# One core: down-projections one tile behind, expert numbers read in places 1 to 5, tiles from step 2 on

## Chip, cores and metric

The kernel runs on one core of a Trainium2 chip. The metric is the time of the device for one execution, in microseconds (us), the median over the runs.

## The reference, cut to what matters

```python
def reference(x, ...):                      # x: 32 x 256 x 128
    xn = _layernorm(x)
    s = _L0_attn_ref(xn, ...)               # gated linear attention, 16 heads, a scan over the 256 positions
    g = _silu(_L0_ffn_ref(xn, router_w, w1, w2))
    return x + s * g

def _L0_ffn_ref(x, router_w, w1, w2):       # 8 experts, each token takes 2
    tokens = x.reshape(-1, 128)
    topk_vals, topk_idx = top_k(tokens @ router_w.T, 2)
    weights = softmax(topk_vals)
    h = gelu(einsum('td,edf->etf', tokens, w1))
    out_all = einsum('etf,efd->etd', h, w2)
    return sum(weights * gathered(out_all, topk_idx))
```

The attention computes q, k, v and a decay from xn, runs `state = state * exp(log_gate) + k v`, reads it with q, normalizes per head, multiplies by `silu(xn Wg + bg)` and by Wo.

## The kernel before

The 8192 tokens are 16 blocks of 512 (4 tiles of 128). Each token has one of 28 pairs of experts. The first part (to about 90 us) normalizes, routes and scatters the tokens into a table in memory, `slots`, ordered by pair, so that each of 91 tiles of 128 rows (`SLOTS`; a few rows are padding) has one pair of experts. The rest is one long schedule that every engine writes out in the same shape: steps `k` from 0 to 14, each with eight places `e` from 0 to 7. There is no scheduler; each engine issues in the order that its loop gives and waits on semaphores.

In a step the attention of block k-1 and the projections of block k+1 are done: on TensorE `past_sums` (place 1), `states` (places 1 to 4, four 128x512 f32 matmuls), `cross` (3), `turn_go` (2), `project` (1, 2, 4, 5), `decay` (5), `out_proj` (7). On ScalarE place 6 holds the exponentials of the step: a table load (`preload_act_table_set`), `decay_exps`, `exponentials`, and a second table load that brings gelu back.

Between these, each place works on a tile of experts. `units(step, e, ahead)` gives the number of the tile that stands `ahead` places further on; before the change tiles fill all eight places from step `FIRST_STEP` = 3 on, so that tile 0 is in step 3, place 0, and tile 90 in step 14, place 2. For a tile u:
- SyncE loads it (`slot`, from line 269 on, a ring of 14), as soon as all tokens are scattered.
- `turn_slots` (L1208) transposes tiles in pairs on TensorE, three places ahead of the first of the pair, and VectorE's `keep_slots` splits them into two f16 parts.
- `read_experts` (L1217) reads the two expert numbers of the tile from SBUF into registers of TensorE's sequencer: two TENSOR_LOADs, each followed by a register operation and a check of the bounds. It stands one place ahead of the tile: in places 0, 6 and 7 between up- and down-projection, in places 2 to 5 behind the down-projection, in place 1 behind the state.
- `up` (L1221) is 12 f16 matmuls of 128 columns into one of two `h_ps`. It waits for the gelu two tiles before.
- ScalarE's `gelu` (L563) writes `h_act`.
- `down` (L1234) is four f32 matmuls of 128 columns (eight rows in the trace) into one of two `y_ps`; it waits for the tile's gelu, and for the mix two tiles before. It stands two places behind `up`.
- ScalarE `weigh_first`, VectorE `add_second` (same place as `down`), ScalarE `silu_tanh` (three behind), VectorE `silu_of` (four), and GpSimd `send_back` (L437, five places behind), which scatters the result to `mixed`.

After step 14 the last two blocks of attention are finished and x + s*g is summed and stored.

`add_bias`, `gate_tanh` and `gate_silu` form the attention's gate: before, the bias of block k+1 is added in step k, place 7 on GpSimd, the tanh is in place 2 and the silu in place 3 of the next step.

## Time and profile before

| | |
|---|---|
| median of 3 runs | 497.48 us (497.19 to 498.09) |
| the profiled execution | 496.19 us |
| its span in the trace | 494.3 us |
| TensorE busy | 364.4 us (74%) |
| VectorE, GpSimd, ScalarE busy | 350.1, 306.1, 277.3 us |
| chain that ended last | TensorE 53%, VectorE 15%, issue 14% |
| granted TensorE clock, mean | 0.941 |

Times of the trace count from the start of the span; the profiled execution took 1.9 us more than its span. "PE" is TensorE's matmuls, "PEld" its weight loads, "PEldq" rows are of its sequencer, which are not counted as busy. "issue" is idle time in which an engine waited for nothing that the profile shows. The granted clock is a share of 2.4 GHz. The end of a matmul in the trace is modelled, so starts are compared.

### The profile page before, as it was taken

Reading aid. Unit: us, or ns where it says so; the run is one execution under the profiler, and the core shown is the slowest. Engines: PE = TensorE matmul, PEld = TensorE weight load, DVE = VectorE, ACT = ScalarE, POOL = GpSimd, SP = SyncE. Lnnn points to the kernel's source line nnn. Section 1 sums busy time; section 2 is a strip of 40 time slices with the busy share of each in tenths; the row PEclk is TensorE's granted clock in tenths of the full one; section 3 lists DMA queues with packets and bytes.
Section 4 is the critical chain, followed back from the end, with each engine's and each line's share of the span. In section 5 each row is a group of like instructions: output and inputs, shape, how many; then the busy total and the mean of one; then the engine's idle time right before and its main releaser. Section 6 shows DMA issues by size and latency. Waiting matters only on the chain.

```text
span 494.3 us, 11449 instructions
## 1 busy us (share of the span) xinstructions
PE 364.4 (74%) x2909; PEld 272.8 (55%) x2909; DVE 350.1 (71%) x807; ACT 277.3 (56%) x608; POOL 306.1 (62%) x340
## 2 busy tenths in 40 slices
PE   0534245565789898989898989899898989875542
PEld 0423122222458676777777776777776767753222
DVE  7986878587676767768584858575767677474995
ACT  1565164424467656675758485747666665744342
POOL 5618877777062838475656648384838474667971
PEclk9999999586999999999999999999999999995875
DMA  5976111233210110212111111111011211011847
GB/s 148 262 210 111 44 44 55 83 114 113 54 33 23 29 50 28 56 31 56 31 53 34 52 33 50 39 41 51 28 56 29 56 28 33 18 34 56 294 124 216
DMA packets 49931, 35.82 MB, mean 72 GB/s; under 512 B 6681, under 2 KB 45345, under 8 KB 49873
## 3 DMA queue, kind: packets, MB, share of 16 engines
q1 hardware_dynamic: 44912, 24.83, 18.4%
q0 software_dynamic: 4960, 10.27, 6.7%
q8 instruction: 30, 0.49, 0.4%
q14 instruction: 29, 0.23, 0.2%
HBM read 16.93 MB, written 18.14 MB: 71 GB/s over the span
## 4 chain that ended last, share of the span: by engine, by line
PE 53%; DVE 15%; issue 14%; POOL 8%; ACT 7%; SPq 1%; DMA 1%; DVEq 0%; POOLq 0%; ACTq 0%
PE y_ps L1239 15%; PE state_ps L1169 10%; PE h_ps L1229 4%; POOL slots L419 3%; PE h_ps L1231 3%; PE h_ps L1230 3%; DVE qs L899 2%; PE misc_ps L1205 2%; PE misc_ps L1107 2%; ACT row L487 2%; PE misc_ps L1265 2%; PE misc_ps L1109 1%; PE misc_ps L1108 1%; PE turn_ps L1212 1%; PE misc_ps L1178 1%
## 5 line engine op out<-in xcount | busy, mean ns | idle before, releaser
L439 POOL DMA_INDIRECT mixed<-silu,slot x91 | 91.9, 1010 | 101.5 <-DVE silu L969 88.5
L1239 PE MATMUL y_ps<-w_sb,h_act 128*128 x728 | 102.7, 284 | 20.6 <-ACT h_act L566 9.5
L1239 PEld LDWEIGHTS y_ps<-w_sb,h_act 128*128 128x128 f32 x728 | 88.4, 191 | 28.0 <-issue 27.5
L959 DVE SCALAR_TENSOR_TENSOR mix<-y_ps,slot,ya 128x128 f32<-128x128 f32 x91 | 31.8, 349 | 76.0 <-ACT ya L571 75.8
L419 POOL DMA_INDIRECT slots<-row,place_u x64 | 64.5, 1007 | 30.8 <-issue 19.0
L1169 PE MATMUL state_ps<-kv,tri 128*128 128x512 f32 x120 | 68.2, 652 | 13.3 <-DVE qs L899 11.6
L566 ACT ACTIVATE h_act<-h_ps 128x512 f32<-128x512 f32 x91 | 54.4, 598 | 31.9 <-PE h_ps L1231 30.2
L506 ACT ACTIVATE proj<-misc_ps 128x448 f32<-128x448 f32 x64 | 34.5, 540 | 58.7 <-PE misc_ps L1109 58.7
L1229 PE MATMUL h_ps<-slot_t,w_hi 128*128 128x128 f16 x364 | 66.0, 219 | 1.5 <-issue 1.0
L1230 PE MATMUL h_ps<-slot_t,w_hi 128*128 128x128 f16 x364 | 65.9, 219 | 0.0
L1231 PE MATMUL h_ps<-slot_t,w_lo 128*128 128x128 f16 x364 | 65.9, 219 | 0.0
L302 POOL TENSOR_TENSOR kv<-k_dec,proj 128x512 f32<-128x512 f32 x56 | 61.5, 1103 | 1.3 <-PE h_ps L1169 0.7
L899 DVE TENSOR_TENSOR qs<-state_ps,q_dec 128x512 f32<-128x512 f32 x58 | 39.7, 684 | 18.3 <-PE state_ps L1169 12.8
L571 ACT ACTIVATE ya<-y_ps,slot 128x128 f32<-128x128 f32 x91 | 33.4, 367 | 28.9 <-PE y_ps L1239 28.7
L907 DVE TENSOR_REDUCE o<-qs 128x128 f32<-128x512 f32 x60 | 41.2, 686 | 2.0
L487 ACT ACTIVATE row<-xs,shift,rstd 128x128 f32<-128x128 f32 x56 | 22.6, 481 | 33.6 <-DVE shift L734 33.6
L1229 PEld LDWEIGHTS h_ps<-slot_t,w_hi 128*128 x364 | 36.5, 100 | 5.8 <-issue 4.5
L1230 PEld LDWEIGHTS h_ps<-slot_t,w_hi 128*128 x364 | 35.6, 98 | 5.4 <-issue 3.6
L969 DVE SCALAR_TENSOR_TENSOR silu<-mix_t,mix 128x256 f32<-128x256 f32 (+1 forms) x46 | 38.3, 832 | 0.0
L1231 PEld LDWEIGHTS h_ps<-slot_t,w_lo 128*128 x364 | 35.6, 98 | 0.0
L1169 PEld LDWEIGHTS state_ps<-kv,tri 128*128 128x128 f32 x120 | 21.1, 207 | 21.8 <-issue 20.8
L309 POOL TENSOR_TENSOR k_dec<-proj,e_neg 128x256 f32<-128x256 f32 x14 | 10.1, 722 | 33.7 <-ACT span_dec L515 22.0
(269 smaller groups left out, 801.8 us busy)
## 6 DMA issues: line engine op xcount, KB each, us to landing
slot<-slots SPq DMA_DIRECT2D x91, 65.5 KB, 1.8
xs<-in_L_attn_inputs_dram SPq DMA_DIRECT2D x32, 128.0 KB, 2.7
out_dram<-xs SPq DMA_DIRECT2D x32, 128.0 KB, 2.0
slots<-pad SPq DMA_DIRECT2D x55, 65.5 KB
back<-mixed SPq DMA_DIRECT2D x7, 256.0 KB, 2.9
mixed<-silu,slot POOLq DMA_INDIRECT x91, 2.3
w_raw<-in_L_ffn_w_dram SPq DMA_DIRECT2D x1, 1024.0 KB, 7.4
w_sb<-in_L_ffn_w_dram SPq DMA_DIRECT2D x2, 512.0 KB, 9.1
```

The lines of the kernel that those rows point to most:

```text
L302: eng.tensor_tensor(kv[i][:, :].rearrange("p (h v k) -> p h v k", h=HEADS, v=DV), kk, vv, ALU.mult).then_inc(kv_done, 1)
L419: pool.indirect_dma_start(slots[:, :], bass.IndirectOffsetOnAxis(place_u[:, t:t + 1], 0), row[:, t, :], None).then_inc(sent[t // TILES], 16)
L439: pool.indirect_dma_start(mixed[:, :], bass.IndirectOffsetOnAxis(slot[u % RING][:, TOKEN:TOKEN + 1].bitcast(U32), 0), silu[u // 2 % SILU][ ...
L566: act.activation(h_act[u % 3][:, :], h_ps[u % 2][:, :], ACT.Gelu).then_inc(gelu_done, 1)
L899: dve.tensor_tensor(qs[i % 2][:, :].rearrange("p (h v k) -> p h v k", h=HEADS, v=DV), bank[:, :].rearrange("p (h v k) -> p h v k", h=HEADS ...
L907: dve.tensor_reduce(o_of(b)[:, i, :].rearrange("p (h v) -> p h v", h=HEADS), qs[i % 2][:, :].rearrange("p (h v k) -> p h v k", h=HEADS, v= ...
L969: dve.scalar_tensor_tensor(out=silu[v % SILU][:, 0:n, :], in0=mix_t[v % 2][:, 0:n, :], scalar=1.0, in1=mix[v % 2][:, 0:n, :], op0=ALU.add, ...
L1169: pe.matmul(bank[:, :], tri[:, :], kv[i][:, :], start=True, stop=True).then_inc(state_done, 1)
L1229: pe.matmul(dst, w1_hi[f][:, w], xh, start=True, stop=False)
L1230: pe.matmul(dst, w1_hi[f][:, w], xl, start=False, stop=False)
L1231: m = pe.matmul(dst, w1_lo[f][:, w], xh, start=False, stop=True)
L1239: m = pe.matmul(y_ps[u % 2][:, i * P:(i + 1) * P], h_act[u % 3][:, (2 * i + f) * P:(2 * i + f + 1) * P], w2_sb[f][:, bass.ds(experts[u][i] ...
```

## The change

It does these things:
- Tiles begin in step 2, place 4. Four places are left free of a tile: place 7 of steps 4, 7, 10 and 13 (`FREE_PLACES`), so that tile 90 stays in step 14, place 2.
- `down` stands one place behind `up`; all that follows it is one place sooner, to `send_back` (four places behind).
- `read_experts` stands in places 1 to 5 alone: behind the down-projection in 2 to 5, behind the state in 1 to 4, eight in a step.
- `gate_tanh` goes to place 5 and `gate_silu` to place 6 of steps 1 to 13; GpSimd's `add_bias` to place 4 of the block's own step; the biases of blocks 0, 1, 2 and 15 are VectorE's.

```diff
@@ -39,9 +39,8 @@
 RING = 14
 SILU = 5
 PADS = NC + RING + 4
-FIRST_STEP = 3
+FIRST_STEP, FIRST_PLACE = 2, 4
 LENT = 2
-UNITS = 8
 GROUPS = 4
 GT = NT // GROUPS
 GB = GT // TILES
@@ -196,8 +195,12 @@
 
         PROJ_SLOTS = (1, 2, 4, 5)
         STATE_SLOTS = (1, 2, 3, 4)
+
+        READ_BEHIND_DOWN, READ_BEHIND_STATE = {2: 1, 3: 2, 4: 3, 5: 4}, {1: 1, 2: 2, 3: 3, 4: 4}
         PAIRS_OF_SLOTS = (SLOTS + 1) // 2
         CONSTS = 44
+
+        FREE_PLACES = [8 * (step - FIRST_STEP) + 7 - FIRST_PLACE for step in (4, 7, 10, 13)]
 
         def wait(eng, s, value):
             if value > 0:
@@ -205,9 +208,16 @@
 
         def units(step, e, ahead):
 
-            at = 8 * (step - FIRST_STEP) + e + ahead
-            u = UNITS * (at // 8) + at % 8
-            return u if at % 8 < UNITS and 0 <= u < SLOTS else None
+            at = 8 * (step - FIRST_STEP) + e - FIRST_PLACE + ahead
+            u = at - sum(p < at for p in FREE_PLACES)
+            return u if at not in FREE_PLACES and 0 <= u < SLOTS else None
+
+        def pair_to_turn(step, e):
+
+            if step == FIRST_STEP and e < FIRST_PLACE:
+                return None
+            u = units(step, e, 3)
+            return u // 2 if u is not None and u % 2 == 0 else None
 
         def last_of_pair(v):
             return min(2 * v + 2, SLOTS)
@@ -442,23 +451,21 @@
             pool.wait_ge(w_small, 16 * 9)
             for k in range(FAR + 1):
                 for e in range(8):
-                    u = units(k, e, -5)
+                    u = units(k, e, -4)
                     if u is not None:
                         send_back(u)
+                    if LENT < k and e == (4 if k < FAR else 0):
+                        add_bias(pool, k)
                     if LENT <= k - 1 < blocks and e < 2:
                         outer(pool, k - 1, 2 + e)
                     if LENT <= k - 1 < FAR - 1 and e == 7:
                         gate_out(pool, k - 1)
-                    if k == FAR and e == 6:
-                        add_bias(pool, k + 1)
                     if LENT <= k < blocks and e == 6:
                         key_decay(pool, k)
                         query_decay(pool, k)
                         outer(pool, k, 0)
                     if LENT <= k < blocks and e == 7:
                         outer(pool, k, 1)
-                    if LENT <= k < FAR and e == 7:
-                        add_bias(pool, k + 1)
 
 
             outer(pool, FAR, 2)
@@ -586,14 +593,14 @@
                 for e in range(8):
                     if units(k, e, 0) is not None:
                         gelu(units(k, e, 0))
-                    u = units(k, e, -3)
+                    u = units(k, e, -2)
                     if u is not None and (u % 2 == 1 or u == SLOTS - 1) and e == 6:
                         silu_tanh(u // 2)
                     if e == 6 and k < FAR:
                         act.preload_act_table_set("natural_log_exp_and_others")
-                    if units(k, e, -2) is not None:
-                        weigh_first(units(k, e, -2))
-                    u = units(k, e, -3)
+                    if units(k, e, -1) is not None:
+                        weigh_first(units(k, e, -1))
+                    u = units(k, e, -2)
                     if u is not None and (u % 2 == 1 or u == SLOTS - 1) and e != 6:
                         silu_tanh(u // 2)
                     if 1 <= k and e == 1:
@@ -606,10 +613,12 @@
                         keep_attn(k - 2, misc_ps[1])
                     if k == 1 and e == 0:
                         gate_tanh(0)
-                    if 1 <= k and e == 2:
+                    if k == FAR and e == 2:
                         gate_tanh(k)
                     if e in PROJ_SLOTS:
                         copy_proj(k + 1, PROJ_SLOTS.index(e))
+                    if 1 <= k < FAR and e == 5:
+                        gate_tanh(k)
                     if e == 6:
                         if k == FAR:
                             gate_tanh(k + 1)
@@ -1022,18 +1031,21 @@
 
             for k in range(FAR + 1):
                 for e in range(8):
-                    u = units(k, e, 3)
-                    if u is not None and u % 2 == 0:
-                        keep_slots(u // 2)
-                    if units(k, e, -2) is not None:
-                        add_second(units(k, e, -2))
-                    u = units(k, e, -4)
+                    if k == FIRST_STEP and e == FIRST_PLACE:
+                        keep_slots(0)
+                    if pair_to_turn(k, e) is not None:
+                        keep_slots(pair_to_turn(k, e))
+                    if 1 <= k < FAR and e == 6:
+                        negative_abs(k + 1)
+                        gate_silu(k)
+                    if units(k, e, -1) is not None:
+                        add_second(units(k, e, -1))
+                    u = units(k, e, -3)
                     if u is not None and (u % 2 == 1 or u == SLOTS - 1):
                         silu_of(u // 2)
-                    if 1 <= k < FAR and e == 6:
-                        negative_abs(k + 1)
                     if k == FAR and e == 5:
                         negative_abs(k + 1)
+                        add_bias(dve, k + 1)
                     if 1 <= k and e == 5:
                         head_var(k - 1)
                     if lent(k - 1) and e < 2:
@@ -1050,18 +1062,20 @@
                         log_gate(k)
                     if k == 1 and e == 0:
                         gate_silu(0)
-                    if 1 <= k <= LENT and e == 0:
+                    if k == 0 and e == 0:
+                        add_bias(dve, 0)
+                    if 1 <= k <= LENT and e == 2:
                         add_bias(dve, k)
-                    if 1 <= k and e == 3:
+                    if k == FAR and e == 3:
                         gate_silu(k)
+                    if k == FIRST_STEP and e == FIRST_PLACE:
+                        keep_slots(1)
                     if lent(k) and e == 6:
                         key_decay(dve, k)
                         query_decay(dve, k)
                         outer(dve, k, 0)
                     if lent(k) and e == 7:
                         outer(dve, k, 1)
-                    if k == 0 and e == 7:
-                        add_bias(dve, 0)
                     if k == FAR and e == 7:
                         log_gate(k + 1)
                     if 1 <= k and e == 7:
@@ -1267,27 +1281,29 @@
 
             def step(k):
                 for e in range(8):
-                    if k == FIRST_STEP - 1 and e == 5:
+                    starts = k == FIRST_STEP and e == FIRST_PLACE
+                    if k == FIRST_STEP and e == 1:
                         pe.wait_ge(table_done, 1)
                         pe.wait_ge(w1_split, 2)
                         pe.wait_ge(w2_loaded, 16 * FH)
-                    u = units(k, e, 3)
-                    if u is not None and u % 2 == 0 and e != 1:
-                        turn_slots(u // 2)
-                    if units(k, e, 0) is not None:
+                    if starts:
+                        turn_slots(0)
+                    v = pair_to_turn(k, e)
+                    if v is not None and e != 1:
+                        turn_slots(v)
+                    if units(k, e, 0) is not None and not starts:
                         up(units(k, e, 0))
-                    u = units(k, 1, 3)
-                    if u is not None and u % 2 == 0 and e == 0:
-
-                        turn_slots(u // 2)
+                    v = pair_to_turn(k, 1)
+                    if v is not None and e == 0:
+
+                        turn_slots(v)
                     if 2 <= k and e == 7:
                         out_proj(k - 2, misc_ps[1])
-                    if units(k, e, 1) is not None and e in (0, 6, 7):
-                        read_experts(units(k, e, 1))
-                    if units(k, e, -2) is not None:
-                        down(units(k, e, -2))
-                    if units(k, e, 1) is not None and e in (2, 3, 4, 5):
-                        read_experts(units(k, e, 1))
+                    if units(k, e, -1) is not None:
+                        down(units(k, e, -1))
+
+                    if e in READ_BEHIND_DOWN and units(k, e, READ_BEHIND_DOWN[e]) is not None:
+                        read_experts(units(k, e, READ_BEHIND_DOWN[e]))
                     if 1 <= k and e == 1:
                         past_sums(k - 1, misc_ps[1])
                     if 1 <= k and e == 3:
@@ -1295,14 +1311,17 @@
                     if 1 <= k and e in STATE_SLOTS:
                         n = STATE_SLOTS.index(e)
                         states(k - 1, n, state_ps, 4 * (k - 1) + n)
-                    if units(k, e, 1) is not None and e == 1:
-                        read_experts(units(k, e, 1))
+                    if e in READ_BEHIND_STATE and units(k, e, READ_BEHIND_STATE[e]) is not None:
+                        read_experts(units(k, e, READ_BEHIND_STATE[e]))
                     if 2 <= k and e == 2:
                         turn_go(k - 2, misc_ps[0])
                     if e in PROJ_SLOTS:
                         project(k + 1, PROJ_SLOTS.index(e))
                     if e == 5:
                         decay(k)
+                    if starts:
+                        up(0)
+                        turn_slots(1)
 
             for b in range(GB):
                 turn_x(b)
```

What this does to the order on TensorE, at place 0 of a step. Before, behind the last matmuls of the up-projection (L1229 to L1231; L1212 is the turn, L1218 the reading, L1239 the down-projection, its ISA row a register operation that carries the wait):

```order
L1231 REGISTER_ALU
L1231 MATMUL h_ps<-slot_t,w_lo 128x128
L1212 MATMUL turn_ps<-ident,slot 128x128 [waits slot_loaded4,slot_t_done]
L1212 MATMUL turn_ps<-ident,slot 128x128 [waits slot_loaded5]
L1218 TENSOR_LOAD expert_at
L1218 ISA x2
L1218 TENSOR_LOAD expert_at
L1218 ISA x2
L1239 ISA [waits mix_done,gelu_done]
L1239 MATMUL y_ps<-w_sb,h_act 128x128
```

Now (line numbers are 14 higher):

```order
L1245 REGISTER_ALU
L1245 MATMUL h_ps<-slot_t,w_lo 128x128
L1226 MATMUL turn_ps<-ident,slot 128x128 [waits slot_loaded6,slot_t_done]
L1226 MATMUL turn_ps<-ident,slot 128x128 [waits slot_loaded7]
L1253 ISA [waits mix_done,gelu_done]
L1253 MATMUL y_ps<-w_sb,h_act 128x128
L1253 REGISTER_ALU
```

The reading is gone from between turn and down-projection, and the down-projection is that of the tile of place 7, not of place 6.

TensorE at place 2, from the end of the down-projection to the step's `turn_go` (L1251). Before:

```order
L1239 MATMUL y_ps<-w_sb,h_act 128x128
L1218 TENSOR_LOAD expert_at
L1218 ISA x2
L1218 TENSOR_LOAD expert_at
L1218 ISA x2
L1169 MATMUL state_ps<-kv,tri 128x512 [waits qs_done,kv_done]
L1251 MATMUL misc_ps<-ident,go 128x128 [waits go_t_done,proj_copied,go_done]
```

Now:

```order
L1253 MATMUL y_ps<-w_sb,h_act 128x128
L1232 TENSOR_LOAD expert_at
L1232 ISA x2
L1232 TENSOR_LOAD expert_at
L1232 ISA x2
L1183 MATMUL state_ps<-kv,tri 128x512 [waits qs_done,kv_done]
L1232 TENSOR_LOAD expert_at
L1232 ISA x2
L1232 TENSOR_LOAD expert_at
L1232 ISA x2
L1265 MATMUL misc_ps<-ident,go 128x128 [waits go_t_done,proj_copied,go_done]
```

A second reading stands behind the state; places 3 and 4 have two as well, places 1 and 5 one.

## Rows read from the trace of the kernel before

**Rows 1.** the page: busy us of each engine, share of the span
```profile
PE 364.4 (74%) x2909; PEld 272.8 (55%) x2909; DVE 350.1 (71%) x807; ACT 277.3 (56%) x608; POOL 306.1 (62%) x340
```

**Rows 2.** by stretch: busy PE, PEld, DVE, ACT, POOL; clock, DMA share, GB/s
```profile
113.60:136.00 22.40, 14.78 (x60) 7.71 (x60) 15.18 (x29) 10.68 (x24) 8.27 (x10) 0.77 0.29 81
...
268.00:294.40 26.40, 24.05 (x214) 19.50 (x215) 18.15 (x37) 17.34 (x40) 16.17 (x16) 1.00 0.15 42
```

**Rows 3.** who waited for whom on TensorE, 160 to 420 us (total, times, longest)
```profile
PE y_ps L1239 <- ACT h_act L566: 8.4, 8, 1.2
PE y_ps L1239 <- issue: 7.7, 19, 0.6
```

**Rows 4.** TensorE in order of time, one step from place 0 (start, us, line)
```profile
267.95 1.15 PE L1239 MATMUL y_ps<-w_sb,h_act 128*128 x8 [1.11 <-ACT h_act L566]
...
269.62 1.15 PE L1239 MATMUL y_ps<-w_sb,h_act 128*128 x8
...
285.06 0.35 PE L1107 MATMUL misc_ps<-wall_hi,xt 128*128 128x448 f16 x1
...
287.72 1.15 PE L1239 MATMUL y_ps<-w_sb,h_act 128*128 x8 [0.46 <-issue]
...
291.12 1.15 PE L1239 MATMUL y_ps<-w_sb,h_act 128*128 x8 [0.42 <-issue]
...
294.21 0.59 PE L1239 MATMUL y_ps<-w_sb,h_act 128*128 x3 [1.04 <-DVE mix L959]
```

**Rows 5.** TensorE's sequencer, one reading: ns min/median/max, first to last start
```profile
L1218 PEldq TENSOR_LOAD <-expert_at x2: 303/304/305, 289.5 to 290.2; - x2
...
L204 PEldq EVENT_SEMAPHORE  x2: 51/51/51, 289.4 to 290.9; - x2
```

**Rows 6.** its waits ahead of a down-projection, an up-projection, a turn
```profile
L204 PEldq EVENT_SEMAPHORE  x2: 51/51/51, 290.9 to 291.5; - x2
...
L204 PEldq EVENT_SEMAPHORE  x2: 51/51/51, 291.5 to 292.5; - x2
```

**Rows 7.** ScalarE in order of time, places 6 to 0
```profile
287.29 0.60 ACT L566 ACTIVATE h_act<-h_ps 128x512 f32<-128x512 f32 x1 [0.71 <-PE h_ps L1231]
287.78 0.41 ACT L578 ACTIVATE mix_t<-mix 128x256 f32<-128x256 f32 x1
288.21 1.28 ACT L593 ACT_TABLE_LOAD   x1
...
292.95 0.60 ACT L566 ACTIVATE h_act<-h_ps 128x512 f32<-128x512 f32 x1
...
294.17 0.61 ACT L566 ACTIVATE h_act<-h_ps 128x512 f32<-128x512 f32 x1
```

**Rows 8.** ScalarE, the gelu of place 6 in step 13
```profile
419.30 0.60 ACT L566 ACTIVATE h_act<-h_ps 128x512 f32<-128x512 f32 x1 [0.71 <-PE h_ps L1231]
```

**Rows 9.** step 2: TensorE; SyncE's first tile loads, us to landing last
```profile
116.26 0.69 PE L1196 MATMUL misc_ps<-proj,k_dec 128*64 128x128 f32 x4 [2.74 <-DVE q_dec L319]
...
128.84 1.10 PE L1169 MATMUL state_ps<-kv,tri 128*128 128x512 f32 x2 [0.93 <-DVE qs L899]
...
132.68 0.59 PE L1178 MATMUL misc_ps<-log_g,decay_sum 128*128 128x256 f32 x2
...
126.03 13.50 SPq L272 DMA_DIRECT2D slot<-slots  x13
...
slot<-slots SPq DMA_DIRECT2D x91, 65.5 KB, 1.8
```

**Rows 10.** end of step 14: GpSimd's and VectorE's rows on block 15
```profile
444.83 1.27 POOL L325 TENSOR_TENSOR proj<-proj,bg_all 128x512 f32<-128x512 f32 x1
...
443.47 0.43 DVE L750 SCALAR_TENSOR_TENSOR kg_neg<-proj 128x256 f32<-128x256 f32 x1 [1.15 <-ACT proj L506]
```

**Rows 11.** TensorE in step 14, first state and a late idle stretch
```profile
429.35 1.02 PE L1169 MATMUL state_ps<-kv,tri 128*128 128x512 f32 x2
...
442.13 0.35 PE L1107 MATMUL misc_ps<-wall_hi,xt 128*128 128x448 f16 x1 [1.76 <-DVE o L891]
```

More of the change, by code:

```diff
@@ L231, in gla_moe_kernel @@
         ROUTE = 33
-        LAST_UNIT_STEP = FIRST_STEP + (SLOTS + UNITS - 1) // UNITS - 1
         block = ctx.enter_context(nc.Block())
```

## Prediction

> **What bounds the kernel now.** I read the page first: TensorE is busy 364.4 us, 74% of the span, more than any other engine [rows 1]. Then the busy times by stretch: from step 4 to step 13 every step of eight tiles takes about 26.3 us, with 24.05 of 26.40 us busy and the full clock in the one shown, while step 2, which has no tiles, is busy 14.78 of 22.40 us [rows 2]. So the tile steps are TensorE's, and step 2 has room. The waits on TensorE between 160 and 420 us are nearly all ahead of the down-projection: 8.4 + 7.7 = 16.1 us under the two largest names, for some ten steps [rows 3].
>
> What those waits are is the point on which all depends. In the timeline of step 8 three down-projections start late, at 267.95 (1.11 us idle), 287.72 (0.46) and 291.12 (0.42), 1.99 us in all [rows 4]; these are the three places (0, 6, 7) in which the expert numbers are read between up- and down-projection. Two of them are called "issue", one is put down to the gelu or, a step later, to VectorE's mix, though neither is what that down-projection waits for (its gelu ran 6.9 us before). So look at the sequencer. One reading of two numbers: its first load starts at 289.5, the instruction behind it at 290.9 [rows 5]. A down-projection holds the sequencer from 290.9 to 291.5, an up-projection with its register arithmetic from 291.5 to 292.5 [rows 6]. Finer, from down-projection starts: up, down, turn and reading take 294.21 - 291.12 = 3.09 us; without turn and reading 269.62 - 267.95 = 1.67 us [rows 4]. I take **reading 1.33, up 1.04, down 0.58, turn 0.13** (sum 3.08). Eight tiles take 8 x (1.33 + 1.04 + 0.58) = 23.6 us of sequencer, and the attention's waits and turns come on top, 1.8 us in the piece of the next check and some 0.4 outside it: about 25.8 of the 26.26 us that a step lasts (267.95 to 294.21). The array looks busy, but its instruction sequencer has next to no spare time anywhere in the step. Check on one piece: from 267.95 to 285.06 (17.11 us [rows 4]) it issues 5 readings, 5 ups and 6 downs, 6.65 + 5.2 + 3.5 = 15.3 us, which leaves 1.8 us for the attention's waits and the turns. The readings behind states and down-projections show no idle array; they still use up the sequencer's time.
>
> **The change, part by part.** *Readings moved.* All eight stay, and 1.33 us each. Three leave places 6, 7 and 0 (4.0 us) and come into places 1 to 5. These had no spare sequencer time, so the piece from the down-projection of place 0 to the fourth projection grows to 17.11 + 3 x 1.33 = 21.1 us. Bounds: 17.1 if the array covers them all, 21.4 at the longest reading that the 0.1 us of [rows 5] allow.
>
> *Down-projection one tile behind.* Now the one at place 0 needs the gelu of place 7. ScalarE runs that 5.66 us after the gelu of place 6 (287.29 to 292.95), behind two table loads and the exponentials [rows 7]. Today the three readings fill this time, and this gelu is used two places later. Now TensorE has, after the up-projection of place 6, two downs, two ups, a turn and the output projection: 2 x 1.67 and about 1 for the output projection, 4.3 us of array (of sequencer 2 x 1.62 and the turn's and output's waits, 3.6); then it waits. The sequencer stands at that wait, so nothing behind it is issued. From the gelu of place 6: 5.66 + 0.60 (gelu) + 0.15 (to start; the down-projection at 291.12 starts 0.2 after the sequencer's wait at 290.9 [rows 4, 6]) = 6.4 us. In half the steps the silu's tanh (0.43, 287.78 to 288.21) falls out of place 6, since the free places turn the parity.
>
> A full step is then 21.1 + 2.23 (projection at 285.06 to gelu at 287.29 [rows 4, 7]) + 6.4 = 29.7 us, or 29.3 without the tanh: **29.5 against 26.26, 3.2 us more**. The Trainium skill says in "Perfetto Trace Analysis", Sequencer Loop, that engine instructions are pushed into a queue and wait there, and that a control instruction executes at the sequencer; by that only the second kind costs what I charge, and the trace agrees: the four output matmuls pass between 289.4 and 289.5 [rows 5].
>
> *Free places.* Steps 4, 7, 10 and 13 have seven tiles. Each saves one reading (1.33). In the first three, place 0 of the next step has no down-projection; the first that can wait is at place 1, for a gelu that ScalarE starts about 0.7 us after the end of its batch (294.17 - 292.95 = 1.22, less some 0.5 for the gelu that is gone [rows 7]) (5.66 + 0.73 + 0.75 = 7.1), and 21.1 - 1.67 = 19.4 us follow: 28.8 us, 0.7 less than 29.5. Together 4 x 1.33 + 3 x 0.7 = 7.4 us.
>
> *Begin in step 2.* My landmark is the gelu of place 6. Slots are loaded from 126.03 on, 13 in 13.5 us [rows 9], so the second tile is issued at 127.1 and lands at 129.2 (1.8 us to landing and 0.3 of issue), 0.4 us behind the start of the third state at 128.84, which stands behind the first turn. Then behind the third state: two readings, up 0, turns, up 1, down 0 and a reading ahead of the decay: 129.4 + 1.33 + 0.2 + 1.04 + 0.3 + 1.04 + 0.58 + 1.33 = 135.3 for the last projection, where the decay behind it started at 132.68; landmark 135.3 + 2.2 = 137.5 (to 139 if slots or VectorE's split are late). With eleven steps: 137.5 + 11 x 29.5 - 7.4 = 454.6. Before it is 419.30 [rows 8]. **Plus 35.3 us.**
>
> *Gates and biases moved.* ScalarE's tanh goes from place 2 to 5, behind the last copy and ahead of the gelu of place 6; up-projection 6 ends only 0.8 us or more after it, so it is hidden (0.3 us a step if not). GpSimd's bias add from place 7 to 4: VectorE and GpSimd have 8 to 10 us idle in a step [rows 2]. Nothing. At the end the bias of block 15 goes from GpSimd, where it ended at 446.10, to VectorE right behind the row at 443.47, some 1.6 us sooner [rows 10]. And step 14 starts lighter: from the landmark to the first state took 429.35 - 419.30 = 10.05 us [rows 8, 11], now 7.1 + 1.0 (down) + 0.5 = 8.6. **Minus 3 us** (bounds 0 and 5).
>
> **Sum.** The profiled execution took 496.19 us (span 494.3): 496.2 + 35.3 - 3 = 528.5. The median of the runs is 1.3 us above that execution, so **529.5 us** in round numbers.
>
> **Rivals.** *A, faster: a stall that isn't there.* If the place-0 wait were hidden, the sequencer's work alone would count: 137.5 + 11 x 26.26 - 4 x (1.33 + 1.04 + 0.58) = 414.6, 4.7 under 419.30, minus 3: 488.5. This decides from 0.7 us of stall a step downward (7.7 / 11); I get 6.4 where 3.6 are covered. It would need ScalarE's batch to shrink by half. 0.05. *B, faster: readings free behind long matmuls.* For it speaks that the readings of places 1 to 5 show no idle array today. All 1.99 us of ten steps go, and four tiles' array time (4 x 1.67 = 6.7) moves into step 2's idle, 4.9 of which come back there: 496.2 - 19.9 - 1.8 - 3 = 471.5. Against it: the sum of the sequencer's pieces fills the step. "TensorE: Matmul & The Clock Gate" of the Trainium skill gives TensorE a queue 64 deep; were readings covered by such a lead, this rival would hold. 0.05. *C, slower but less:* the array keeps a lead that swallows half of the added readings (2 us a step): 528.5 - 22 = 507. The down-projection at 285.06 less 0.95 shows such a lead of under 1 us. 0.12. *D, slower still: the clock.* TensorE will stand about 2.1 us in each step. An idle of 2.74 us ahead of 116.26 was followed by rows at the lower level (mean 0.77 in that stretch), one of 1.76 us ahead of 442.13 was not [rows 2, 9, 11]. If it falls to 1.2 GHz for a third of each step, 6 us of array time double, and half shows: 33 us more, 562. 0.08.
>
> **How the numbers follow.** Forecast 0.70, own range 518 to 541 (reading 1.28 to 1.4, free places, landmark, tail). A 0.05, B 0.05, C 0.12, D 0.08. The range reaches down through C and leaves out A, B and most of D: 504 to 545. Under 0.2% (1 us) a measurement of this kernel cannot tell from no change; hardly any case ends there: faster 0.10, same 0.02, slower 0.88.
>
> **What the new profile would show.** Steps of 29 to 30 us, those behind free places about 1 us less; TensorE's idle at place 0 put down to gelu, some 2 us, in seven or eight steps, and none at places 6 and 7; the gelu of place 7 still 5.2 to 5.7 us behind that of place 6; sequencer readings only between place 1 and place 5, 1.3 us each, with small idle gaps of the array between them; the last tile's gelu near 466 instead of 431.6. I am wrong if place 0 starts without wait, or if places 1 to 5 keep to 17 us.

## The result and the profile after

The changed kernel takes **535.75 us** (median of 4 runs, 534.85 to 536.42) against 497.78 us (497.19 to 499.64): 1.0755 times the time before, 95% interval 1.072 to 1.0789, so 38 us slower. Ratios, here and below, compare the fast executions of both kernels alone, while medians are over all (one of the 4 of the kernel with paired loads is slow). The profiled execution took 535.21 us, its span is 533.2 us. The forecast was 529.5 us, with a range of 504 to 545 us.

The page, busy us of each engine [rows 1]:

```profile
PE 380.5 (71%) x2909; PEld 275.9 (52%) x2909; DVE 355.1 (67%) x808; ACT 278.3 (52%) x608; POOL 307.7 (58%) x339
```

By stretch, from the gelu of place 6 to the next one, from step 2 to 8 with one left out, and under them the 6.5 us behind a stall of TensorE (busy us of PE, PEld, DVE, ACT, POOL, then clock, DMA share, GB/s) [rows 2]:

```profile
142.45:171.38 28.93, 24.80 (x215) 19.23 (x215) 18.14 (x37) 17.19 (x38) 12.84 (x13) 1.00 0.11 29
171.38:199.39 28.01, 24.75 (x215) 19.20 (x215) 19.23 (x35) 17.19 (x38) 16.34 (x16) 1.00 0.15 39
199.39:229.06 29.67, 24.56 (x195) 18.14 (x195) 18.53 (x34) 16.07 (x36) 15.81 (x16) 0.94 0.12 33
...
258.41:287.38 28.97, 25.73 (x213) 20.56 (x213) 16.87 (x38) 17.34 (x38) 15.99 (x17) 0.94 0.13 36
287.38:316.44 29.06, 24.95 (x195) 18.34 (x195) 17.40 (x35) 16.38 (x36) 15.59 (x15) 0.94 0.13 36
```

```profile
264.50:271.00 6.50, 6.46 (x40) 5.31 (x41) 3.85 (x10) 3.06 (x8) 5.12 (x5) 0.74 0.09 28
```

A step lasts 29 us where it lasted 26.3, and the array has hardly more to do in it. The waits on TensorE from 160 to 420 us (total, times, longest) [rows 3]:

```profile
PE y_ps L1253 <- ACT h_act L573: 16.4, 9, 2.6
PE misc_ps L1121 <- issue: 8.0, 15, 0.7
PE state_ps L1183 <- issue: 4.2, 8, 0.7
PE misc_ps L1219 <- issue: 3.3, 9, 0.5
```

The wait ahead of the down-projection (y_ps) was spread over places 0, 6 and 7 under three names; now it is once a step, for the gelu (at place 0, or at place 1 behind a free place), and the "issue" waits have gone over to projections, states and the cross product, where the readings now stand. One such wait, in TensorE's timeline of step 7 (places 0 and 1) and in ScalarE's of places 6 to 0 (start, us, line) [rows 4, 7]:

```profile
264.54 1.44 PE L1253 MATMUL y_ps<-w_sb,h_act 128*128 x8 [1.82 <-ACT h_act L573]
...
267.06 1.89 PE L1253 MATMUL y_ps<-w_sb,h_act 128*128 x8
```

```profile
258.41 0.60 ACT L573 ACTIVATE h_act<-h_ps 128x512 f32<-128x512 f32 x1 [0.65 <-PE h_ps L1245]
...
259.33 1.28 ACT L600 ACT_TABLE_LOAD   x1
...
262.52 1.28 ACT L628 ACT_TABLE_LOAD   x1
263.81 0.60 ACT L573 ACTIVATE h_act<-h_ps 128x512 f32<-128x512 f32 x1
```

The gelu of place 7 starts 5.40 us behind that of place 6 (5.10 in the steps where the silu's tanh is not in place 6; 5.66 in the kernel before); the down-projection at place 0 starts 0.73 us behind it, TensorE having stood 1.82 us. Behind the stall the same down-projections take 1.44 and 1.89 us in place of 1.15, and the stretch has a granted clock of 0.74: part of it ran at the lower level of 1.2 GHz.

### The profile page after: what moved, and what is told of

It is laid out like the page before. It is cut to its first block, busy times and chain, and to the rows that moved or that the text cites. A ratio compares the mean times of both kernels' runs of the same rounds, so it can differ in the third digit from the quotient of the medians.

```text
span 533.2 us, 11449 instructions
## 1 busy us (share of the span) xinstructions
PE 380.5 (71%) x2909; PEld 275.9 (52%) x2909; DVE 355.1 (67%) x808; ACT 278.3 (52%) x608; POOL 307.7 (58%) x339
## 4 chain that ended last, share of the span: by engine, by line
PE 45%; issue 14%; ACT 9%; POOL 4%; DVE 3%; DMA 1%; SPq 0%; ACTq 0%; DVEq 0%; POOLq 0%
PE y_ps L1253 12%; PE state_ps L1183 9%; PE h_ps L1243 3%; PE h_ps L1245 3%; PE h_ps L1244 3%; ACT L628 3%; PE misc_ps L1121 2%; DVE silu L978 2%; PE misc_ps L1122 2%; PE misc_ps L1123 2%; PE misc_ps L1219 2%; PE turn_ps L1226 1%; ACT h_act L573 1%; PE misc_ps L1265 1%; PE misc_ps L1192 1%
## 5 line engine op out<-in xcount | busy, mean ns | idle before, releaser
L448 POOL DMA_INDIRECT mixed<-silu,slot x91 | 93.2, 1024 | 133.8 <-DVE silu L978 122.7
L1253 PE MATMUL y_ps<-w_sb,h_act 128*128 x728 | 104.3, 287 | 22.3 <-ACT h_act L573 22.3
L1253 PEld LDWEIGHTS y_ps<-w_sb,h_act 128*128 128x128 f32 x728 | 90.4, 195 | 27.0 <-issue 24.6
L428 POOL DMA_INDIRECT slots<-row,place_u x64 | 65.9, 1029 | 30.8 <-issue 19.0
L1183 PE MATMUL state_ps<-kv,tri 128*128 128x512 f32 x120 | 73.1, 695 | 14.0 <-DVE qs L908 7.6
L1243 PE MATMUL h_ps<-slot_t,w_hi 128*128 128x128 f16 x364 | 69.2, 223 | 0.8 <-issue 0.2
L1244 PE MATMUL h_ps<-slot_t,w_hi 128*128 128x128 f16 x364 | 68.9, 222 | 0.0
L1245 PE MATMUL h_ps<-slot_t,w_lo 128*128 128x128 f16 x364 | 68.8, 222 | 0.0
L578 ACT ACTIVATE ya<-y_ps,slot 128x128 f32<-128x128 f32 x91 | 33.5, 368 | 28.0 <-PE y_ps L1253 27.6
L978 DVE SCALAR_TENSOR_TENSOR silu<-mix_t,mix 128x256 f32<-128x256 f32 (+1 forms) x46 | 40.3, 875 | 0.1
L494 ACT ACTIVATE row<-xs,shift,rstd 128x128 f32<-128x128 f32 x56 | 22.6, 481 | 34.1 <-DVE shift L743 34.1
L1121 PE MATMUL misc_ps<-wall_hi,xt 128*128 128x448 f16 x64 | 25.1, 393 | 13.6 <-issue 10.1
L1183 PEld LDWEIGHTS state_ps<-kv,tri 128*128 128x128 f32 x120 | 22.2, 218 | 20.8 <-issue 19.7
```

Source lines behind the costliest of these rows:

```text
L428: pool.indirect_dma_start(slots[:, :], bass.IndirectOffsetOnAxis(place_u[:, t:t + 1], 0), row[:, t, :], None).then_inc(sent[t // TILES], 16)
L448: pool.indirect_dma_start(mixed[:, :], bass.IndirectOffsetOnAxis(slot[u % RING][:, TOKEN:TOKEN + 1].bitcast(U32), 0), silu[u // 2 % SILU][ ...
L978: dve.scalar_tensor_tensor(out=silu[v % SILU][:, 0:n, :], in0=mix_t[v % 2][:, 0:n, :], scalar=1.0, in1=mix[v % 2][:, 0:n, :], op0=ALU.add, ...
L1183: pe.matmul(bank[:, :], tri[:, :], kv[i][:, :], start=True, stop=True).then_inc(state_done, 1)
L1243: pe.matmul(dst, w1_hi[f][:, w], xh, start=True, stop=False)
L1244: pe.matmul(dst, w1_hi[f][:, w], xl, start=False, stop=False)
```

## Experiments

The prediction's theory: TensorE's sequencer sets the pace, a reading costs it 1.33 us anywhere, and the three readings taken out of places 6, 7 and 0 open a stall there for the gelu of place 7. Ratios are to the kernel before, run beside, with their 95% intervals. Steps are the mean distance of the gelus of place 6 from step 3 to step 13; by that measure the kernel before has 26.37 us and the changed one 29.02 us.

**Only the readings put back** (the changed kernel; the other two parts stay):

```diff
+if units(k, e, 1) is not None and e in (0, 6, 7):
+    read_experts(units(k, e, 1))
 if units(k, e, -1) is not None:
     down(units(k, e, -1))
-if e in READ_BEHIND_DOWN ...:
-    read_experts(units(k, e, READ_BEHIND_DOWN[e]))
+if units(k, e, 1) is not None and e in (2, 3, 4, 5):
+    read_experts(units(k, e, 1))
...
```

> The changed kernel with its readings of the expert numbers put back one place ahead of their use (one in each place); the down-projection stays one place behind, the start stays four places sooner. Theory 1 (TensorE's sequencer sets the pace; the stall at place 0 comes from the three readings taken out of places 6, 7 and 0, which had filled the 6.4 us that the gelu of place 7 needs): steps go back from 29.0 us to 26.3 us, no idle time at place 0 put down to the gelu, and the whole is 142.4 (gelu of place 6 in step 2) + 319.1 - 11 x 2.7 + 71.6 = about 503 us, or less where the moved readings also cost in places 1 to 5; by the sum of before's own eleven intervals (290 less 8 for the free places) it is 496. So 490 to 504 us. Theory 2 (the down-projection one place behind costs by itself, whatever the readings do): the step stays at 28.5 us or more and the time stays above 525 us.

Measured: 503.98 us, ratio 1.0109 (1.0056 to 1.0163), step 26.17 us. Of the 38 us the readings' place is some 32. Theory 1 holds, at its upper end. It had no waits for the gelu left, and there are some (7.2 us between 160 and 450 us, 6 times). Where a name could mislead, the distances of the gelus of place 6 decide: the three steps behind a free place still have their first down-projection at place 1, 6.87 us behind the gelu of place 6, at a granted clock of 0.93, and last 26.01, 25.73 and 25.91 us. That is some 0.4 us less than the mean of the others (26.3), though a tile less takes 2.95 us off the sequencer. In these steps ScalarE's batch and the lower clock behind it set the pace, not the sequencer.

**Only the readings moved, and only the down-projection moved** (the kernel before). The first takes the two dictionaries of the change, the second turns -2 into -1 ahead of `down`, `weigh_first` and `add_second` and the offsets behind them likewise.

> The kernel before, with only the readings moved to places 1 to 5; the down-projection stays two places behind. Theory 1: the sequencer's whole work per step is unchanged, and the down that needs the gelu of place 7 now stands at place 1, behind one up and one down more, so that at most 1.2 us of a stall is left at place 1: step 26.3 to 27.5 us, time 498 to 511 us, likeliest 508. Theory 2 (the lag costs by itself): 497 us, as before. Theory 3 (the moved readings cost by themselves, their gaps in places 1 to 5 being the whole +2.7 us a step): step 29 us, time 527 us or more.

> The kernel before, with only the down-projection (and what follows it on ScalarE, VectorE and GpSimd) one place behind the up-projection; readings and start as before. Theory 1: the sequencer's work between the gelu of place 6 and the down of place 0 is some 7.6 us, above the 6.4 us that the gelu of place 7 needs, so no stall: 495 to 498 us. Theory 2 (the lag costs by itself): a stall of 2 us at place 0 of each step, time 520 us or more. Theory 3 (the moved readings alone cost): 497 us.

Measured: readings alone 538.36 us, ratio 1.0808 (1.0754 to 1.0863), step 30.07 us; down-projection alone 498.95 us, ratio 1.0019 (0.9991 to 1.0046), step 26.56 us. The latter is 1 us above its forecast. So the lag costs nothing by itself, and **theory 1 as I had worded it fell for the readings**: they cost as much with a lag of two places, where I had given 1.2 us a step at most. The time is that of theory 3; whether its reason holds too is the question of the window below. ScalarE's and TensorE's timelines of the kernel with the readings alone, around one gelu of place 7, say why:

```profile
279.75 0.60 ACT L567 ACTIVATE h_act<-h_ps 128x512 f32<-128x512 f32 x1 [0.92 <-PE h_ps L1232]
280.67 1.28 ACT L594 ACT_TABLE_LOAD   x1
284.11 1.28 ACT L620 ACT_TABLE_LOAD   x1
285.41 0.60 ACT L567 ACTIVATE h_act<-h_ps 128x512 f32<-128x512 f32 x1
```

```profile
286.24 0.23 PE L1230 MATMUL h_ps<-slot_t,w_hi 128*128 128x128 f16 x1 [0.99 <-ACT h_act L567]
```

The instruction that waits is the *up*-projection of place 1. It writes into the one of two h_ps buffers that the gelu of place 7 reads (`gelu_done >= u - 1`). I had looked at the down-projection alone. With a lag of two the up at place 1 meets the same gelu that with a lag of one the down at place 0 meets: 6.5 us behind the gelu of place 6 here, 6.1 in the step shown of the changed kernel, and places 1 to 6 then follow with all eight readings. Beside it TensorE waits 1.3 us a step at the second state product for VectorE; more on that below.

**One reading more**, used by nothing:

```diff
+if FIRST_STEP <= k and e == 3:
+    pe.value_load(expert_at[0:1, 0:1], min_val=0, max_val=P * (EXPERTS - 1))
+    pe.value_load(expert_at[0:1, P:P + 1], min_val=0, max_val=P * (EXPERTS - 1))
```

> The kernel before, with one reading more (both numbers loaded again from a fixed place and never used) in each of steps 3 to 14, behind the state product of place 3. Theory 1 (the sequencer sets the pace, and a reading costs it 1.33 us anywhere): 12 x 1.33 = 16 us more, 513 us; step 27.6 us in place of 26.3. Rival (TensorE's array is the bound and a reading hides behind a long matmul that is queued ahead of it): 497 to 500 us.

Measured: 512.52 us, ratio 1.0278 (1.0217 to 1.034), step 27.81 us: 1.4 us a step for a reading placed behind a 128x512 state product. Forecast were 513 us and 27.6. Theory 1 holds, and rival B of the prediction (readings free behind long matmuls) is refuted for this place.

**The window taken away.** If the stall is ScalarE's batch between the gelus of places 6 and 7, a shorter batch must free the changed kernel, its readings left where they are. Both table loads go; the exponentials and logarithms between them, not shown in the cut, become tanh of the same tiles, so this kernel leaves that part of the reference out, and only its time counts:

```diff
-if e == 6 and k < FAR:
-    act.preload_act_table_set("natural_log_exp_and_others")
...
-if k < FAR:
-    act.preload_act_table_set("gelu_and_others")
```

> The changed kernel with ScalarE's two table loads (1.28 us each) left out of every step but the last: the exponentials and logarithms between them are computed as tanh of the same tiles, so this part of the reference is not computed and only the time is of use. In the changed kernel's trace TensorE's sequencer reaches the down-projection of place 0 at 292.2 us, 4.9 us behind the gelu of place 6, and goes on at 294.2 us when the gelu of place 7 is done. Theory 1 (what the readings in places 6, 7 and 0 had filled is this window of ScalarE's): without the table loads that gelu is done 3.8 us behind the gelu of place 6, before the sequencer comes, so 1.9 us or somewhat more go out of each of 11 steps: step 27.1 us (26.3 to 27.4), 513 us (505 to 517). Rival (the readings in places 1 to 5 cost by where they stand, waits there included, and the wait at place 0 only takes up what would be lost anyway): step 28.5 us or more, 529 us or more.

Measured: 505.04 us, ratio 1.0166 (1.0102 to 1.0231), step 26.36 us; forecast were 513 us (505 to 517) and 27.1 (26.3 to 27.4), so it gave more than expected. The gelu of place 7 now starts 2.73 us behind that of place 6, in the timeline of ScalarE:

```profile
250.13 0.60 ACT L575 ACTIVATE h_act<-h_ps 128x512 f32<-128x512 f32 x1 [0.66 <-PE h_ps L1245]
...
252.86 0.58 ACT L575 ACTIVATE h_act<-h_ps 128x512 f32<-128x512 f32 x1
```

and of the 16.4 us that TensorE waited for it 0.5 are left (160 to 420 us), though "issue" ahead of the projections is no smaller than before:

```profile
PE y_ps L1253 <- ACT h_act L575: 0.5, 2, 0.3
```

By TensorE's down-projections the end of the stall comes 1.95 us sooner in the mean of the ten steps, as forecast (1.9). The other 0.7 of 2.66 us lie behind it, where the granted clock is now 1.00 in every step. So both halves of the theory stand: the readings in places 1 to 5 cost because places 6, 7 and 0 cannot give their time back while ScalarE holds the gelu. What is not shown is the other control, the kernel before without the table loads; that its step would stay at 26.4 us is argued from the sequencer's sum.

**The third part, and the fourth.** Both moves in the kernel before, without early start and without the moved gates and biases; then the changed kernel without its early start and free places (`FIRST_STEP, FIRST_PLACE = 3, 0`, an empty `FREE_PLACES`); then the moved gates and biases alone. Part of that move is VectorE's `negative_abs` of the next block, which goes ahead of `add_second` in place 6:

> The kernel before with both moves (the down-projection one place behind, the readings in places 1 to 5) and without the third: tiles begin at place 0 of step 3, as before. It stands to the changed kernel by the early start alone. Theory 1 (the readings' move gives each full step 29.5 us or so, and the early start costs by itself, since step 2 then carries tiles behind a first turn that waits for its slots, and the four free places give back less): gelu of place 6 of step 3 at 155.8 us, ten steps of 29.5 us, last part 74 us: 525 us profiled, 522 to 530 us, thus 6 to 13 us faster than the changed kernel. Rival (the early start pays for itself, four tiles fewer behind step 3): 536 us or more.

> The changed kernel without its early start and its four free places (tiles begin at place 0 of step 3); lag, readings and the moved gates and biases are kept. Theory 1 (the moved gates and biases give a step 1 us or so, which is why the changed kernel's step is 29.0 us and that of the kernel before with both moves 30.5): step 29 to 29.7 us, time 527 to 536 us, and the early start is worth little either way. Theory 2 (the four free places are what shortens the changed kernel's steps, and the moved gates and biases cost and give nothing, as predicted): step 30.5 us, 543 to 547 us.

> The kernel before with only the gates and biases moved as the change moves them (GpSimd's addition of the bias from place 7 to place 4 of the next step, ScalarE's tanh of the gate from place 2 to place 5, VectorE's product behind it from place 3 to place 6). Theory 1 (the sequencer sets the step, whatever GpSimd and VectorE do): 495 to 499 us, step 26.3 us. Rival (VectorE's stalls beside GpSimd's element-wise work stand on the path, 3.4 us of them in nine steps): up to 4 us less, 493 to 495 us.

Measured: 544.93 us, ratio 1.0946 (1.089 to 1.1001), step 30.51 us; 526.74 us, ratio 1.0573 (1.0526 to 1.062), step 29.22 us; 494.33 us, ratio 0.9931 (0.9904 to 0.9957), step 26.36 us.

Against the first of them theory 1 was wrong by 20 us (525 forecast, 545.2 profiled). Some 10 of them are its ten steps (30.5 us for 29.5), some 9 its first landmark, which I had left at 155.8 us although step 3 has moved readings too: 164.5 us here, 159.0 with the readings alone. The second came out 0.3 us below its range. The third, at 494.33 us, lies in its rival's range of time, but with theory 1's step: what it gives, some 0.7%, stands in the tail alone (60.3 us from the last gelu to the end of the span, 62.7 before).

Once the readings are moved, the gates and biases are worth 1.3 us a step, 30.51 to 29.22. Of this 0.3 us is the clock: seven of the ten steps without them have a granted clock of 0.94, and the three at 1.00 last 30.24 us. The remainder is 1.0 us. ScalarE's batch in the first and in the second kernel shows where most of it comes from:

```profile
319.64 0.42 ACT L534 ACTIVATE kg_neg<-kg_neg 128x256 f32<-128x256 f32 x1 [0.48 <-DVE kg_neg L751]
```

```profile
312.06 0.43 ACT L538 ACTIVATE kg_neg<-kg_neg 128x256 f32<-128x256 f32 x1
```

Without the move the exponential waits 0.48 us for VectorE's `negative_abs`. With it the wait is gone, the gelu of place 7 starts 5.10 us behind that of place 6 in place of 5.69, and TensorE stands 1.29 us in place of 1.80.

The **early start costs**: 1.0755 against 1.0573, some 9 us. By the two traces the gelu of place 6 in step 3 comes at 171.38 in place of 163.13 us (+8.3), and the ten steps behind it, four of them a reading shorter and three a place, take 290.2 in place of 292.2 us (-2.0); the last part takes 0.8 us more. A free place saves a reading and two projections, but the step behind it still waits for ScalarE's batch, now at place 1.

**Cheap readings.** By the rows of one reading a number's load is 0.30 us of 0.65; the remainder is the run-time check of its range. Without it, and then with one load for both registers, which the table's own range of 0 to 15 times 128 allows:

```diff
-experts[u] = [pe.value_load(expert_at[0:1, i * P + u:i * P + u + 1], min_val=0, max_val=P * (EXPERTS - 1))
-              for i in range(2)]
+pair = expert_at[0:1, 0:2 * P].rearrange("p (i u) -> p i u", i=2)[:, :, u:u + 1].rearrange("p i u -> p (i u)")
+experts[u] = nc.values_load_multi_w_load_instructions(pair, engines=[mybir.EngineType.PE], min_val=0, max_val=P * (EXPERTS - 1),
+    skip_runtime_bounds_check_because="the kernel's own table: 128 times 0 to 15")[1]
```

> The kernel before with readings of two instructions where six were: the two numbers are loaded without the check of their range (which is 0 to 15 by the table's making). By the rows of one reading a number takes 0.65 us of the sequencer, of which the load is 0.30 us. Theory 1 (the sequencer sets the step): it loses up to 8 x 2 x 0.3 = 5 us of 26.3 us, and the array's 24 to 25 us of work are the next bound: step 24.2 to 25.2 us, ten steps and the start and end with them some 12 to 22 us less: 475 to 486 us. Rival (the array is the bound already and the sequencer runs ahead of it): 494 to 498 us.

> The kernel before with each reading as one instruction: one load fills both registers, without the check. Theory 1: the reading falls from 1.33 us of the sequencer to 0.3 to 0.65 us; with the array as the next bound this gives no more than the kernel without the check does, within 3 us: 473 to 485 us. Were the load's time per number (0.65 us for two), it would be equal to it to within 1 us. Rival (array-bound): 494 to 498 us.

> The changed kernel, all three moves kept, with each reading as one load of both numbers. Theory 1 (the moved readings' sequencer time is what the changed kernel lost): places 1 to 5 lose 8 x 0.7 to 8 x 1.0 us = 5.6 to 8 us of their 22 us and are then the array's; the array still stands some 2 us a step for the gelu of place 7: step 25 to 26.5 us, time 485 to 500 us, so some 40 us faster than the changed kernel but not clearly faster than the kernel before. Theory 2 (the down-projection one place behind, or the clock, is what was lost): it stays above 520 us.

Measured: 493.38 us, ratio 0.9918 (0.9851 to 0.9985); 491.46 us, ratio 0.9857 (0.9798 to 0.9916); and in the changed kernel 493.5 us, ratio 0.9922 (0.9873 to 0.9971). The first two came out between their forecasts (475 to 486 and 473 to 485 us) and the rival's 494 to 498: there is another bound just beneath the sequencer's. Both have a step of 25.87 us, in each of the ten the same to 0.02 us, though one load of two numbers takes 0.53 us and two loads some 0.60 (sequencer's instructions of the paired reading, 280 to 310 us):

```profile
L1219 PEldq TENSOR_LOAD <-expert_at x10: 521/526/559, 279.6 to 308.1; - x10
```

A step that ignores the sequencer's share is set by something else. The changed kernel answers to theory 1: the same cheap load takes 8.3% of before's time out of it (1.0755 to 0.9922, some 41 us), so what the readings cost there was sequencer time (all eight are cheaper in it, not only the three that moved). In the kernel with paired loads and nothing else, VectorE and GpSimd in order of time in places 1 and 2, and TensorE's second state product:

```profile
292.72 3.18 DVE L969 SCALAR_TENSOR_TENSOR silu<-mix_t,mix 128x256 f32<-128x256 f32 x1
295.82 0.47 DVE L884 SCALAR_TENSOR_TENSOR past<-misc_ps,span_dec,same_head 128x256 f32<-128x256 f32 x1
296.22 0.67 DVE L899 TENSOR_TENSOR qs<-state_ps,q_dec 128x512 f32<-128x512 f32 x1
```

```profile
292.08 1.28 POOL L332 TENSOR_TENSOR go<-o_n,gate 128x512 f32<-128x512 f32 x1
293.31 1.07 POOL L302 TENSOR_TENSOR kv<-k_dec,proj 128x512 f32<-128x512 f32 x1
294.34 1.27 POOL L325 TENSOR_TENSOR proj<-proj,bg_all 128x512 f32<-128x512 f32 x1
```

```profile
297.04 1.10 PE L1169 MATMUL state_ps<-kv,tri 128*128 128x512 f32 x2 [1.35 <-DVE qs L899]
```

VectorE's silu, 0.41 us elsewhere, lasts 3.18 us: it ends 0.3 us behind the last of three element-wise operations that GpSimd runs back to back. Behind it the chain goes past, qs, state product, and TensorE stands 1.35 us. Of VectorE and GpSimd the Trainium skill says in "SBUF — State Buffer", Who interferes with whom, that a VectorE operation with two inputs in SBUF contends with a GpSimd operation that reads SBUF, over ports that one of them locks and the other waits for. The trace agrees, and shows more: the silu ends only behind the last of three operations, so it pays for the queue of element-wise work that GpSimd has. That the ports are the cause is the page's; the runs show that the silu's length follows the queue. The third of the three is the bias that the change moves to place 4. So, both together:

> The kernel before with the moved gates and biases and each reading as one load of both numbers; lag of two places, start as before. With the readings of one load alone the step was 25.87 us to the hundredth in each, and TensorE stood 1.3 us a step at the second state product for VectorE, whose silu took 3.2 us in place of 0.4 while GpSimd ran three element-wise operations, the addition of the bias among them. Theory 1 (with the sequencer relieved that chain sets the step, and the moved bias takes 1.3 us out of it): step 24.6 to 25.2 us, time 477 to 486 us, the fastest of all. Rival (the chain's length is that of the gelu of place 7, held by ScalarE's two table loads, and is left as it was): step 25.9 us, 491 us.

Measured: **474.0 us, ratio 0.9523 (0.949 to 0.9557)**, faster than both kernels, step 24.38 us, both a little below the forecast (477 to 486 us, 24.6 to 25.2). VectorE and GpSimd at the same place, and the whole step by stretch:

```profile
284.13 1.94 DVE L969 SCALAR_TENSOR_TENSOR silu<-mix_t,mix 128x256 f32<-128x256 f32 x1
```

```profile
283.49 1.27 POOL L332 TENSOR_TENSOR go<-o_n,gate 128x512 f32<-128x512 f32 x1
284.71 1.07 POOL L302 TENSOR_TENSOR kv<-k_dec,proj 128x512 f32<-128x512 f32 x1
```

```profile
275.01:299.39 24.38, 23.76 (x215) 19.34 (x215) 17.67 (x37) 16.99 (x38) 16.32 (x17) 1.00 0.17 46
```

The silu is 1.24 us shorter, the bias that left took 1.27, and the step is 1.49 us shorter; the gelu of place 7, 0.26 us sooner (5.40 us behind that of place 6 in place of 5.66), accounts for the rest. TensorE is busy 23.76 of 24.38 us, but even here the up-projection of place 1 waits for that gelu in each of the ten steps, 4.6 us in all from 160 to 420 us. So the step starts from ScalarE's batch and is not shown to be the array's alone.

## Why the prediction was right, point by point

Beside the profiled execution's 535.21 us stands a sum of 528.5 us.

- **What bounds the kernel** (the sequencer, 1.33 us a reading): right. One reading more costs 1.4 us a step, cheap readings give 41 us back in the changed kernel. In the kernel before they give 6 us only: what I had not seen is that another chain lies at 25.87 us, 0.5 us beneath the sequencer's 26.37: ScalarE's batch, VectorE's late silu, the second state product.
- **Readings moved**: from the down-projection of place 0 to the next gelu of place 6 I had 21.1 + 2.2 = 23.3 us; the trace has 264.54 to 287.38 = 22.84.
- **The stall at place 0**: 6.4 us behind the gelu of place 6 forecast, 6.13 measured, with 1.82 us idle where I had put 2.1. The mechanism was right for the changed kernel, but "down-projection one tile behind" was named as its cause, and that is not so: without the lag the up-projection of place 1 waits for the same gelu, and a step costs 3.7 us more (30.07) where both moves cost 4.1 (30.51), each without the moved gates. What matters is the readings' place.
- **Full step**: 29.5 forecast; 29.2 in the kernel without free places. Part of that is luck. Without the moved gates and biases, which the sum put at nothing, both moves give 30.2 us at full clock. There the stall ends 6.42 us behind the gelu of place 6, as forecast, but VectorE's chain holds the second state product for 1 us, which the sum did not have. The gates and biases then take 1.0 us out.
- **Free places**: the mis-sized term. I had 7.4 us from four of them, 1.33 in the step that holds one and 0.7 in the step behind; the trace has 2.3 (11 x 29.22 less the 319.14 between the landmarks). Of the steps with a free place two last 28.0 us, 1.2 less than a full one as forecast, and two last 28.97 us. Those behind one last 29.67, 29.06 and 29.70 us, no less than a full one. There the first wait is at place 1, as forecast (294.26 us, 1.85 us idle, 6.9 us behind the gelu of place 6; 7.1 forecast), but these three and the two of 28.97 us are the five steps with a granted clock of 0.94, all others having 1.00. The first state product behind the wait, in such a step and in a full one at 1.00, shows what that costs:

```profile
206.27 1.21 PE L1253 MATMUL y_ps<-w_sb,h_act 128*128 x8 [2.62 <-ACT h_act L573]
...
208.30 1.92 PE L1183 MATMUL state_ps<-kv,tri 128*128 128x512 f32 x2
```

```profile
325.55 1.02 PE L1183 MATMUL state_ps<-kv,tri 128*128 128x512 f32 x2
```

From the down-projection of place 1 to the next gelu of place 6 the three steps take 22.6 us in the mean, the full ones at 1.00 take 21.4 to 21.7. The two of 28.97 us are 1.0 longer than those of 28.0, 0.3 of it stall. By these figures the clock took some 4.5 us of the 5.1 that are missing (an estimate: 3 x 1.05 + 2 x 0.7). So the steps behind a free place would have saved their 0.7 us, and lost more to the clock, which the sum had at nothing.
- **Begin in step 2**: the other one, 5 us too early (137.5 forecast). ScalarE's first and last landmark in the changed kernel [rows 8]:

```profile
142.45 0.60 ACT L573 ACTIVATE h_act<-h_ps 128x512 f32<-128x512 f32 x1 [0.40 <-PE h_ps L1245]
...
461.59 0.60 ACT L573 ACTIVATE h_act<-h_ps 128x512 f32<-128x512 f32 x1 [0.40 <-PE h_ps L1245]
```

SyncE's first loads of slots and TensorE in step 2 show where they went [rows 9]:

```profile
127.88 3.67 SPq L281 DMA_DIRECT2D slot<-slots  x4
```

```profile
129.70 0.33 PE L1226 MATMUL turn_ps<-ident,slot 128*128 128x128 f32 x1 [1.97 <-DMA slot<-slots]
130.86 0.33 PE L1226 MATMUL turn_ps<-ident,slot 128*128 128x128 f32 x1 [0.82 <-DMA slot<-slots]
132.27 2.04 PE L1183 MATMUL state_ps<-kv,tri 128*128 128x512 f32 x2 [1.08 <-issue]
135.22 0.31 PE L1243 MATMUL h_ps<-slot_t,w_hi 128*128 128x128 f16 x1
```

The first turns wait for their slots, 2.8 us in all; behind them stands a state product that needs no slot, which then starts at 132.27 and not at 128.84. I had let the loads begin at 126.03 us as before, 1.85 us too early, and had not counted that everything behind the wait is late with it. A reading that I had put behind this product stands ahead of it: the 1.08 us called issue. (It is the fourth of its step, not the third.) And from 132.2 to 135.5 us the granted clock is 0.50: the product takes 2.04 us in place of 1.10.
- **Gates and biases at nothing**: true in the kernel before but for its tail, wrong once readings are moved (1.0 us a step at full clock) or cheap (1.5). VectorE's idle of 8 us in a step was no argument, since one late silu and one late `negative_abs` stand on chains.
- **Tail**: 3 us forecast, 71.6 us from the last landmark in place of 75.0, 3.4.

Together: full steps 11 x 29.22 for 11 x 29.5 (-3.1), free places 2.3 for 7.4 (+5.1), begin +5.0, tail -0.4: 528.5 + 6.6 = 535.1. Errors of both signs stand in a sum that came within 1.3%; that they cancel in part is luck, the mechanism is not.

Of the rivals, A (no stall) is seen only where ScalarE's batch is halved, and comes out at 505 us, not at its 488.5: there the first landmark is 6 us later than in its sum, and the free places, for which it took 11.8 us off, give nothing (eleven steps last 290.5 us, 26.4 each). D (the clock) is there, but small: some 4.5 us in the steps, not 33, since a mean of 0.94 is about an eighth of a step at the lower level, in five steps of eleven, where the rival had a third of every step. B is refuted, C not needed. (In C the row at 285.06 us is a projection, not a down-projection.)

## What to carry to other kernels

An engine that is busy 24 of 26 us can still be held by its instruction stream. Add up what each register load and wait ahead of it takes, and double one of them in an experiment before trusting the busy share. Work that looks wasteful may stand in a shadow: before moving it, ask which semaphore the *next* instructions on that engine, all of them and not the one that the change speaks of, are waiting for, and put it where that wait is. And two bounds can lie 0.5 us apart, so that removing either gives little (1.4% and 0.7% here) and both together much (4.8%).

## What was unexpected of the hardware

A register load of one number on TensorE's sequencer is 0.30 us, one of two numbers 0.53 us; its range check doubles the first to 0.65. A stall of 1.8 us of TensorE was followed by a stretch with a granted clock of 0.74 (264.5 to 271 us), with down-projections of 1.44 and 1.89 us. One of the same 1.82 us ahead of 235.19 us was not: that step has 1.00, as has the one around 409 us with the same stall. After 1.29 us (ahead of 148.28 us) the clock stayed at 1.00 too (144 to 160 us). So the length of the stall alone does not say whether the clock falls. A VectorE operation of 0.41 us took 3.18 us beside three GpSimd operations and 1.94 us beside two.

What stays open: why the readings alone (30.07 us a step) cost more than all parts without the early start (29.22 us). The traces show where: TensorE goes on 6.49 us behind the gelu of place 6 in place of 5.83, and waits 1.3 us in place of 0.6 for VectorE at the second state product. The moved gates and biases take out both kinds of wait in the kernel with both moves, but they were not tried with the readings alone.
